# A split ratio, moved idle products, a reordered close and 92 products nobody reads

**Profiler page.** The page is one execution under the profiler, slowest core; times in us unless marked ns, Lnnn a source line. Parts: engine busy times, 40 slices in busy tenths (PEclk is TensorE's granted clock), DMA queues, the critical chain, the costliest instruction groups (busy, mean ns, idle before and its releaser), DMA issues. The chain is left out here.

```text
span 1705.9 us, 46110 instructions
## 1 busy us (share of the span) xinstructions
PE 1417.1 (83%) x10944; PEld 978.9 (57%) x10944; DVE 1448.4 (85%) x5825; ACT 1251.0 (73%) x3426; POOL 1065.1 (62%) x1493
## 2 busy tenths in 40 slices
PE   3999465999999999999999999999999899996710
PEld 2644232666666666666666666666666666665300
DVE  5878636888899999999999999999999888884387
ACT  2355254888889898999999999899898877774320
POOL 4422263666677778878888787778887766555100
PEclk9999787899999999999999999999999999997955
DMA  8012524111112211212111122211121100001196
GB/s 328 1 45 69 184 48 81 32 29 36 33 47 55 51 49 49 58 51 54 48 48 48 54 52 55 54 49 50 49 60 42 50 19 18 18 18 37 50 358 242
DMA packets 166282, 116.00 MB, mean 68 GB/s; under 512 B 122577, under 2 KB 126801, under 8 KB 166226
## 3 DMA queue, kind: packets, MB, share of 16 engines
q1 hardware_dynamic: 166226, 115.33, 23.0%
HBM read 50.26 MB, written 33.55 MB: 49 GB/s over the span
## 5 line engine op out<-in xcount | busy, mean ns | idle before, releaser
L1706 ACT ACTIVATE ex<-bank,nbias 128x512 f32<-128x512 f32 (+3 forms) x1024 | 542.4, 547 | 35.2 <-DVE bank L1229 34.9
L1229 DVE TENSOR_SCALAR_CACHE_REDUCE bank<-bank,nesc 128x512 f32<-128x512 f32 (+3 forms) x1024 | 507.8, 553 | 58.6 <-PE bank L1975 57.4
L2004 PE MATMUL bank<-vs,pr 128*128 (+1 forms) x2560 | 336.2, 281 | 19.5 <-DVE att L1277 19.1
L2004 PEld LDWEIGHTS bank<-vs,pr 128*128 128x128 f32 x2560 | 318.0, 198 | 56.5 <-DVE att L1277 29.9
L1723 ACT ACTIVATE pr<-bank 128x128 f32<-128x128 f32 (+3 forms) x512 | 232.8, 455 | 121.1 <-PE bank L1987 120.2
L1549 POOL TENSOR_SCALAR ex<-ex,gam 128x128 f32<-128x128 f32 (+3 forms) x512 | 306.2, 609 | 0.0
L1973 PE MATMUL bank<-ks,hall 96*128 (+2 forms) x1024 | 269.8, 309 | 34.4 <-DMA hall<-hall 21.7
L1256 DVE CUSTOM_DVE_ANT_0 df<-ex 128x128 f32<-128x128 f32 (+3 forms) x512 | 265.9, 538 | 3.0 <-POOL ex L1549 1.8
L1987 PE MATMUL bank<-cst,df 128*128 128x128 f32 x1280 | 237.7, 285 | 33.5 <-ACT pr L1723 30.5
L1706 ACT ACTIVATION_READ_ACCUMULATOR ex<-bank,nbias 128x1 f32 x1024 | 233.0, 228 | 0.0
L1975 PE MATMUL bank<-mask_b,ident_b 128*128 128x128 bf16 x1024 | 210.0, 224 | 0.0
(11 more groups left out here) (360 smaller groups left out, 3009.7 us busy)
## 6 DMA issues: line engine op xcount, KB each, us to landing
hall<-turned SPq DMA_DIRECT2D x336, 64.0 KB, 2.1
x_dram<-hall SPq DMA_DIRECT2D x8, 1024.0 KB, 4.9
hall<-x_dram SPq DMA_DIRECT2D x8, 1024.0 KB, 14.3
c_y<-y_dram SPq DMA_DIRECT2D x8, 1024.0 KB, 14.3
out_dram<-hall SPq DMA_DIRECT2D x8, 1024.0 KB, 4.7
hall<-in_x SPq DMA_DIRECT2D x7, 1024.0 KB, 14.0
x<-x_dram SPq DMA_DIRECT2D x28, 256.0 KB, 2.7
x_dram<-x SPq DMA_DIRECT2D x28, 256.0 KB, 2.7
```

What stands on the lines that cost most here:

```text
L1229: dve.tensor_scalar(part, part, nesc[:, 0:1], None, ALU.mult, ALU.min, accum_out=nbias[:, j, i, a:a + 1]).then_inc(bias_done.sem, 1)
L1706: ac.activation(ex[j % 4][:, a, lo:hi], energy(j, i)[:, a, :], ACT.Exp, bias=nbias[:, j, i, a:a + 1], scale=-1.0, accum_out=esum[:, j, i, ...
L2004: mm = pe.matmul(bank[:, 7, t * DV:(t + 1) * DV], pr[j % 2][:, lo + k * P:lo + (k + 1) * P], val, start=(k == 0), stop=(k == t))
```

**Old kernel.**

| | us |
|---|---|
| three runs, median (lowest to highest) | 1709.64 (1707.56 to 1713.64) |
| the profiled execution, time / span | 1708.26 / 1705.9 |
| busy PE / DVE / ACT / POOL | 1417.1 / 1448.4 / 1251.0 / 1065.1 |
| first energies of the bodies begin | at 268.43 |
| last attention copy on VectorE (L1277) begins | at 1566.24 |

**Computes.**

```python
def ffn(x):                                   # routed layer, 16 experts sharing one weight
    S = softmax(x @ router_w + router_b)
    G, idx = top_k(S.T, tokens // 16)
    y = zeros.at[idx].add(G * (x[idx] @ expert_w + expert_b))

def attention(x):                             # differential attention, 16 heads, 4 key groups
    e0, e1 = rope(q0) @ rope(k0).T, rope(q1) @ rope(k1).T      # causal
    diff = softmax(e0) - lam * softmax(e1)
    att = softmax(diff, causal) @ v
    return (rms(att) * w * 0.2) @ Wo

x = x + 0.5 * ffn(layernorm(x))               # x is 8 x 512 x 512
x = x + attention(layernorm(x))
x = x + 0.5 * ffn(layernorm(x))
```

**Modification.**

`gam` was `esum0 * rsum1 * lam`, one VectorE instruction for each half with two scalar operands from memory; it becomes `rsum1 * lam` with one, and GpSimd multiplies by `esum0` in place of the constant 1.0. TensorE issues 92 products of 512 columns at the end of its prologue. The idle products of slots 2 and 3 (four each) go to slot 0 (eight each). The closing lists are reordered on all four engines, and the router product is split from the expert product.

```diff
+WARM = 92
@@ VectorE gamma
-ins = dve.tensor_scalar(gam[:, j, i:i + 1], esum[:, j, i, 0:1], rsum[:, j, i, 1:2],
-                        lam[:, ds(h, 1)], ALU.mult, ALU.mult)
+ins = dve.tensor_scalar(gam[:, j, i:i + 1], rsum[:, j, i, 1:2], lam[:, ds(h, 1)], None,
+                        ALU.mult)
@@ GpSimd scale
-gp.tensor_scalar(ex[j % 4][:, 1, lo:hi], ex[j % 4][:, 1, lo:hi], gam[:, j, i:i + 1], 1.0,
-                 ALU.mult, ALU.mult).then_inc(scaled.sem, 1)
+gp.tensor_scalar(ex[j % 4][:, 1, lo:hi], ex[j % 4][:, 1, lo:hi], esum[:, j, i, 0:1],
+                 gam[:, j, i:i + 1], ALU.mult, ALU.mult).then_inc(scaled.sem, 1)
@@ TensorE prologue, after its last transposes
+for i in range(WARM):
+    pe.matmul(bank[:, 5, :], ident_h[:, :], we_h[:, i % KT, :], start=True, stop=True)
@@ TensorE side work
-{1: [prep(turn_x)], 2: [idle(4)], 3: [idle(4, False)], 4: [prep(project(0, 0))],
+{0: [idle(8, False), idle(8)], 1: [prep(turn_x)], 4: [prep(project(0, 0))],
@@ TensorE closing
+def close_route(q):
+    xt2_out.wait(pe, LAST + q)
+    three(pe, c_bank(2, q)[:, 0:NX], *parts(c_xt2(q), wr_h, wr_l, 0, NX)).then_inc(route_done.sem, 1)
 def close_expert(q):
     xt2_out.wait(pe, LAST + q)
-    three(pe, c_bank(2, q)[:, 0:NX], *parts(c_xt2(q), wr_h, wr_l, 0, NX)).then_inc(route_done.sem, 1)
...
     expert(0)(LAST - 1)
-    expert(1)(LAST - 1)
-    prob_done.wait(pe, 2 * pair(NT - 1, STEPS - 1) + 1)
-    att_out.wait(pe, (NT // TB) * H - 1)
     close_heads(0)
     close_o(0)
     close_heads(1)
+    expert(1)(LAST - 1)
     close_o(1)
     close_heads(2)
+    close_turn2(0)
     close_o(2)
-    close_turn2(0)
-    close_expert(0)
     close_heads(3)
+    close_route(0)
     close_o(3)
     close_turn2(1)
+    close_expert(0)
+    close_route(1)
+    close_turn2(2)
     close_expert(1)
-    close_turn2(2)
+    close_turn2(3)
+    close_route(2)
     close_expert(2)
-    close_turn2(3)
+    close_route(3)
     close_expert(3)
@@ VectorE closing (its start; ScalarE and GpSimd are reordered in the same manner)
 def closing():
+    normalise2(LAST - 1)
     close_sums(0)
-    normalise2(LAST - 1)
     close_sums(1)
+    close_norm(0)
+    take_logits(LAST - 1)
     close_sums(2)
+    close_low(0)
+    close_norm(1)
     close_sums(3)
-    close_norm(0)
-    close_low(0)
-    take_logits(LAST - 1)
-    close_norm(1)
+    close_norm(2)
     close_low(1)
```

More of the change, by code:

```diff
@@ L1486, in closing @@
                 def closing():
+                    normalise2(LAST - 1)
                     close_sums(0)
-                    normalise2(LAST - 1)
                     close_sums(1)
+                    close_norm(0)
+                    take_logits(LAST - 1)
                     close_sums(2)
+                    close_low(0)
+                    close_norm(1)
                     close_sums(3)
-                    close_norm(0)
-                    close_low(0)
-                    take_logits(LAST - 1)
-                    close_norm(1)
+                    close_norm(2)
                     close_low(1)
-                    close_norm(2)
+                    close_add(0)
+                    close_norm2(0)
                     close_low(2)
-                    close_add(0)
                     close_norm(3)
-                    close_low(3)
-                    close_norm2(0)
                     close_low2(0)
                     close_add(1)
+                    close_low(3)
                     close_norm2(1)
-                    close_low2(1)
                     close_add(2)
@@ L1509, in closing @@
                     close_norm2(2)
+                    close_low2(1)
                     close_low2(2)
                     close_add(3)
+                    close_norm2(3)
                     close_logits(1)
-                    close_norm2(3)
                     close_low2(3)
@@ L1672, in closing @@
                     root2(LAST - 1)
+                    low2(LAST - 1)
                     close_root(0)
-                    low2(LAST - 1)
                     close_root(1)
@@ L1677, in closing @@
                     close_root(3)
-                    for q in range(CLOSE):
-                        close_root2(q)
+                    close_root2(0)
+                    close_root2(1)
+                    close_root2(2)
+                    close_root2(3)
                 run_bodies(gp,
@@ L1900, in closing @@
                 def closing():
-                    for q in range(CLOSE):
-                        close_square(q)
+                    close_square(0)
                     high2(None, LAST - 1)
+                    close_square(1)
+                    close_square(2)
                     take_x2(LAST - 1)
                     close_high(0)
+                    close_square(3)
                     close_take(0)
-                    take_y(None, LAST - 1)
                     close_high(1)
@@ L1910, in closing @@
                     close_take(1)
+                    close_high2(0)
+                    take_y(None, LAST - 1)
+                    close_take(2)
                     close_high(3)
-                    close_high2(0)
-                    close_take(2)
+                    close_take2(0)
+                    close_take(3)
                     close_high2(1)
-                    close_take2(0)
                     close_high2(2)
-                    close_y(0)
-                    close_take(3)
                     close_take2(1)
                     close_high2(3)
+                    close_y(0)
+                    close_take2(2)
+                    close_take2(3)
                     close_y(1)
-                    close_take2(2)
                     close_y(2)
-                    close_take2(3)
                     close_y(3)
@@ L2161, in close_heads @@
                     al_done.wait(pe, LAST + q)
+                    if q == 0:
+                        prob_done.wait(pe, 2 * pair(NT - 1, STEPS - 1) + 1)
+                        att_out.wait(pe, (NT // TB) * H - 1)
                     if q >= 2:
```

**After the run.** Run time stayed within half a per cent, down by 0.21%.

Over 20 runs each the kernel takes 1706.95 us in the median (1702.26 to 1715.19) against 1710.06 before: a ratio of 0.9979, 95% interval 0.9970 to 0.9988. That is 3 us faster. The profiled execution took 1707.86 us with a span of 1705.3 us.

The account below looks back on a forecast made before the run. The prediction took VectorE to set the pace in the 33 bodies. From 1709.6 us it took 24 (ratio), 1.5 (92 products) and 2.5 (closing order), with 0 for the idle products: 1682 us, 1668 to 1702 in 8 of 10 cases.

Parts of the forecast that it names:

- the cheaper ratio: In the 33 bodies: 72 ns less on VectorE, 512 times, 37 us, of which two thirds, 24 us, shorten the kernel.
- a term forecast at 2 to 3 us: At the close: the new order starts the last tiles' turns earlier and takes logits before expert products, 2 to 3 us less.
- VectorE sets the pace: In the 33 bodies: VectorE, busy 384.1 of 400 us, bounds the time; energies are always there before it is.
- GpSimd's slack: In the bodies: GpSimd, busy 321.7 of 400 us and a step ahead of the difference, absorbs 40 us more scaling.
- its other side: In the bodies: GpSimd's scaling delays VectorE's difference, 40 us, ending about 1713 us; no own chance, 0.04 for slower overall.
- The price itself: GpSimd's scaling in the bodies: a second scalar from memory costs 78 ns more at 256 columns, 579 against 501.
- in slack: 0: In bodies at either end: the moved idle products, four more per body, fall in slack and cost 0.
- The 92 products: Before the first body: they fill a wait, delay nothing, and TensorE then works at full speed, 1 to 2 us less.

**Why the prediction was wrong.**

The change was forecast to bring 28 us (1682 us, 1668 to 1702) and brought 3 (1706.95 us). Nearly all of the forecast, 24 us, stood on the cheaper ratio, and the ratio in both its halves brought 0.16%, some 3 us, when it was changed alone. That is the main cause. The 3 us of the whole are what is left of two parts that nearly cancel: the new closing order took off 0.62%, and the moved idle products, forecast at nothing, put 0.58% back. The direction was right, and that was luck: it came from a term forecast at 2 to 3 us, and not from the one on which the forecast stood.

**VectorE does not set the pace.** The forecast read from VectorE's 384 busy us of 400, and from the lack of waits for energies, that 37 us less on VectorE would shorten the bodies by 24. With VectorE's cheaper ratio alone, GpSimd's scaling as it was, the kernel took 1713.21 us against 1712.64, a steady body 39.40 us against 39.39. The failed step is "VectorE sets the pace". The saving of 60 ns (72 were forecast) falls 16 times in a body, 0.97 us in all. Of it 0.60 us came back on VectorE itself, as longer differences beside GpSimd's work, and 0.38 as idle time. So a part of the saving did reach VectorE's load, and the body did not shorten by it. VectorE was seldom kept waiting at the head of a step, but other waits run through all engines: TensorE waits for ScalarE's output, VectorE's `an` (the attention output times its scale) for GpSimd's root, GpSimd's root for VectorE's sums, the next weighing on TensorE for VectorE's copy of a head. Waits from 600 to 1000 us of the kernel before (total us, times, longest):

```profile
PE bank L1987 <- ACT pr L1723: 9.8, 20, 0.6
...
DVE an L1397 <- POOL ast L1660: 6.0, 10, 0.6
POOL ast L1660 <- DVE ast L1391: 5.5, 10, 0.6
PEld bank L2004 <- DVE att L1277: 5.0, 20, 0.3
```

That these waits close a ring which sets the 39.39 us of a body is read from the trace; no run shortened one of them.

**GpSimd's slack was no slack.** With GpSimd's second scalar alone the kernel took 1719.18 us, 6.5 more, though GpSimd was busy only 322 of 400 us. The forecast left this cost out of its sum, since GpSimd has slack and works a step ahead; it named it as its other side, with 1713 us, and gave that too small a chance. The price itself held: 78 ns a scaling were forecast, and in this run it rose by 82 in the mean of the four widths. That is 156 ns a step, 1.25 us a body, all of it on the path on that other side; 0.54 us a body reached it. With both halves the steady body is 39.73 us. The whole kernel with both halves and nothing else was still 0.16% faster; its granted clock was 0.931 in the median against 0.927, and why the split ratio goes with less half clock stays open. How the body grew from 39.39 is seen on VectorE, in the timeline of the kernel before and then after:

```profile
938.03 0.68 DVE L1256 CUSTOM_DVE_ANT_0 df<-ex 128x512 f32<-128x512 f32 x1
...
946.93 0.69 DVE L1397 TENSOR_TENSOR an<-att,ast 128x512 f32<-128x512 f32 x1 [0.59 <-POOL ast L1660]
```

```profile
937.19 1.03 DVE L1257 CUSTOM_DVE_ANT_0 df<-ex 128x512 f32<-128x512 f32 x1
...
937.66 1.62 POOL L1550 TENSOR_SCALAR ex<-ex,esum,gam 128x128 f32<-128x128 f32 x2
...
946.22 0.69 DVE L1398 TENSOR_TENSOR an<-att,ast 128x512 f32<-128x512 f32 x1 [0.72 <-POOL ast L1661]
```

A difference of 512 columns took 0.68 us at this place before and takes 1.03 now, beside GpSimd's work; it takes 1.03 with GpSimd's half alone as well. The head sums, GpSimd's root, `an`, the copy of a head and TensorE's weighing follow 0.17 us later, counted from the energies at the head of the body. Of TensorE's eight steps in a body two grew, by 0.16 us each, and six kept their length to 0.01. In the second of the two it is GpSimd's rotation of a projected tile that comes 0.17 us later still, behind its scaling.

The Trainium skill, "SBUF — State Buffer", section "Who interferes with whom", says that a VectorE instruction with two inputs in SBUF and a GpSimd instruction that reads SBUF keep each other out, since the second input comes through a read port that they share. The difference has two such inputs and the scaling reads SBUF. The trace agrees in kind: at 256 columns the difference rose from 459 to 540 ns with no change to it, and to 538 ns with VectorE's half alone, where GpSimd's instructions are the old ones and only the difference begins sooner. Differences of 256 columns with no GpSimd instruction beside them took 409 to 427 ns with and without the shorter ratio; those that begin while a scaling runs went from 492 to 806 ns in the mean, and the unchanged scaling from 501 to 568. So moving the ratio shifted what overlaps with what, and the long ones are those that overlap. That the shared port is the reason is not shown.

**The moved idle products were not "in slack: 0".** With them moved and nothing else the kernel took 1721.69 us against 1710.98, a ratio of 1.0058, which takes back what the closing order brought. With the late ones alone put back, the changed kernel took 1696.51 us, a ratio of 0.9919 in place of 0.9979. Nobody reads the products, but they stand in TensorE's order. At body 27 they wait for the last prepared tile, and put ahead of the energies they pass this wait on: VectorE stood 5.5 us, against 1.1 with them behind. Bodies 26 to 30 took 209.9 us, against 195.0; 201 to 203 us is what other kernels with the late products behind took, so the part of the gap beyond 7 to 9 us may be the granted clock of one profile. In the first bodies the same move helps: bodies 1 to 4 take 153.0 us in place of 159.2, at a granted clock of 0.98 in place of 0.93. Body 0 and the close take 3.5 and 3.7 us more in the kernel with this move alone, and no run shows why.

**The close was mis-sized.** The turns do come earlier, as forecast; the term of 2 to 3 us was too small: with the new order alone the kernel took 1701.20 us against 1712.64, a ratio of 0.9938, 10.6 us. The first turn after the last attention copy comes 3.7 us sooner, since GpSimd's root no longer stands ahead of it, and TensorE's waits for copies of turned tiles fell from 9.9 us to 2.2, which is most of the rest.

**The 92 products** were forecast at 1 to 2 us less; alone they measured a ratio of 1.0007 (0.9994 to 1.0020), no difference. The clock behind them did rise, from 0.62 to 1.00 between 270 and 275 us, and body 0 was 0.7 us shorter, but bodies 1 to 4 were 0.6 longer. That they delay nothing held, though they took 21.7 us and not 19.8.

Added up, the four parts alone give -0.62% (close), -0.16% (ratio), +0.07% (92 products) and +0.58% (idle products), -0.13% together, and the whole change measured -0.21%: the parts add up to it within their intervals.

**What to carry to other kernels.**

An engine that is busy 96% of a stretch need not set its pace: where, as here, three engines are busy 91 to 96%, trace what the slowest step of TensorE's order waited for before pricing a saving, or take the saving alone and read the length of one steady body. Filler work is not free because nobody reads it; ask what it waits for, and what stands behind it in the same queue. In a drained end with little work per tile, look at every wait for a copy and put another tile's products there.

**What was not expected of the hardware.**

Taking 60 ns off one instruction made others longer: the difference at 256 columns went from 459 to 538 ns and GpSimd's scaling of that width from 501 to 568, with no other change than the shorter ratio (at 512 columns the difference fell from 729 to 715). A run of 92 products issued without a wait, begun at full clock, was granted half clock for 3.4 us near its beginning and full clock for the rest of the run. Half-clock stretches of 3.4 us come in the middle of the bodies at other places in each profile, and each costs 0.5 to 1.7 us; in the five kernels with a steady body of 39.4 us bodies 5 to 25 took 831.2 to 837.8 us, a spread larger than the whole effect of this change.
